# Last stage of a fused two-layer kernel: more blocks done chunk by chunk, a ring of five y tiles, and the output passes spread out

**Trace summary.** How to read it: one execution, slowest core, us unless ns; L and a number is a source line. 1 busy time by engine, 2 the same in 40 slices (tenths; PEclk the granted TensorE clock), 3 DMA queues, 4 the chain that set the end, 5 groups by cost and what they waited for, 6 DMA issues and landing times.

```text
span 2036.9 us, 26150 instructions; the slowest of 8 cores (1994.3 to 2036.9 us)
## 1 busy us (share of the span) xinstructions
PE 1903.8 (93%) x9288; PEld 864.1 (42%) x9288; DVE 1031.0 (51%) x1521; ACT 554.6 (27%) x783; POOL 190.7 (9%) x365
## 2 busy tenths in 40 slices
PE   6999999999998979988999999999999999999970
PEld 2434444444443334433544444444444444444430
DVE  0674456664444457736235555756326555324348
ACT  3433233231322233322133333333112111112020
POOL 3001111110000000010000000000000001111100
PEclk9999999999998989998999999999999999999985
DMA  9959889999999979995369998898437879838964
GB/s 149 170 91 160 133 139 145 147 144 143 184 217 189 204 158 217 231 201 104 86 166 252 251 257 224 241 264 222 107 117 245 268 253 310 265 114 281 323 234 165
DMA packets 118048, 395.72 MB, mean 194 GB/s; under 512 B 13728, under 2 KB 13728, under 8 KB 117152
## 3 DMA queue, kind: packets, MB, share of 16 engines
q0 software_dynamic: 48656, 192.14, 51.9%
q1 hardware_dynamic: 69264, 201.91, 30.6%
HBM read 405.18 MB, written 126.88 MB: 261 GB/s over the span
## 4 chain that ended last, share of the span: by engine, by line
PE 75%; DMA 15%; DVE 6%; issue 2%; ACT 1%; SPq 0%; POOL 0%; DVEq 0%; ACTq 0%; POOLq 0%
PE P_ L513 67%; DMA zr_<-zd 7%; DMA xr_<-yd 2%; DMA out<-xr_ 2%; PE P_ L407 2%; DMA w_<-wA 1%; DMA U_<-xT 1%; PE psE_ L513 1%; PE P_ L523 1%; DMA yd<-xr_ 1%; DVE xr_ L655 1%; DVE U_ L665 1%; ACT sqb_ L876 1%; PE psM_ L530 1%; DVE U_ L662 1%
## 5 line engine op out<-in xcount | busy, mean ns | idle before, releaser
L513 PE MATMUL P_<-U_,w_ 128*128 128x512 bf16 x7808 | 1721.2, 381 | 18.3 <-ACT sqe_ L866 15.9
L513 PEld LDWEIGHTS P_<-U_,w_ 128*128 128x128 bf16 x7808 | 766.4, 98 | 950.2 <-issue 38.8
L601 DVE TENSOR_TENSOR accS_<-accS_,zst_ 128x512 f32<-128x512 f32 x186 | 128.2, 689 | 365.7 <-ACT sqe_ L866 365.4
L865 ACT ACTIVATE zst_<-P_,bis 128x512 bf16<-128x512 f32 x190 | 129.9, 684 | 452.2 <-PE P_ L513 302.4
L866 ACT ACTIVATE sqe_<-P_,bis 128x512 bf16<-128x512 f32 x254 | 173.0, 681 | 0.0
L920 ACT CAST U_<-xr_ 128x1024 bf16<-128x1024 f32 x64 | 66.9, 1045 | 387.7 <-DVE xr_ L655 387.7
L614 DVE TENSOR_TENSOR accQ_<-accQ_,sqe_ 128x512 f32<-128x512 f32 x248 | 169.5, 684 | 0.0
L959 POOL DMA_DIRECT2D w_<-wA x120 | 64.4, 545 | 881.6 <-PE P_ L513 737.4
L865 ACT ACTIVATE U_<-P_,bis 128x512 bf16<-128x512 f32 x64 | 44.0, 687 | 375.8 <-PE P_ L523 324.1
L650 DVE TENSOR_TENSOR zr_<-zr_,mb_ 128x1024 bf16<-128x1024 bf16 x96 | 66.0, 687 | 158.6 <-DMA zr_<-zd 158.0
L655 DVE TENSOR_TENSOR xr_<-xr_,zr_ 128x1024 f32<-128x1024 f32 x96 | 117.6, 1225 | 17.3 <-DVE zr_ L652 17.3
(11 more groups left out here) (94 smaller groups left out, 620.6 us busy)
## 6 DMA issues: line engine op xcount, KB each, us to landing
w_<-wA POOLq DMA_DIRECT2D x120, 512.0 KB, 11.6
w_<-wsF POOLq DMA_DIRECT2D x66, 544.0 KB, 7.1
w_<-wsF POOLq DMA_DIRECT2D x66, 512.0 KB, 8.0
xr_<-xT SPq DMA_DIRECT2D x64, 512.0 KB, 10.8
yd<-xr_ SPq DMA_DIRECT2D x64, 512.0 KB, 8.8
zd<-zst_ SPq DMA_DIRECT2D x96, 256.0 KB, 11.2
zr_<-zd SPq DMA_DIRECT2D x96, 256.0 KB, 10.7
xr_<-yd SPq DMA_DIRECT2D x48, 512.0 KB, 7.9
```

The lines of the kernel that those rows point to most:

```text
L513: m = t.matmul(tgt[:], wt[:, q * 128:(q + 1) * 128], col(U[c], k), start=(k == 0), stop=(k == KT - 1 and kind != "F"))
L601: held(v.tensor_add(tgt, tgt, src))
L865: a.activation(z, bank(n)[:], AF.Identity, bias=b)
```

**Old kernel.**

| what | us |
|---|---|
| median of 3 runs | 2032.73 |
| lowest, highest | 2032.44, 2093.38 |
| profiled execution, own time | 2038.41 |
| its span, slowest core (core 1) | 2036.9 |
| spans of the 8 cores | 1994.3 to 2036.9 |
| TensorE busy, share of the span | 1903.8 (93%) |
| VectorE busy | 1031.0 (51%) |
| ScalarE busy | 554.6 (27%) |
| DMA, mean over the span | 194 GB/s |

**Reference program.**

```python
def _layernorm(x, eps=1e-5):
    m = mean(x, -1); v = var(x, -1)
    return (x - m) / sqrt(v + eps)

# x: (4, 4096, 4096) float32; all weights are 4096 x 4096, biases 4096
def attn(x, weight, bias):
    return einsum('bsi,oi->bso', x, weight) + bias

def ffn(x, W_base, b_base, W_router, lora_A, lora_B):   # E=8 experts, rank R=16, top 2
    xf = x.reshape(-1, d)
    probs = softmax(xf @ W_router.T)
    topk_p, topk_i = top_k(probs, 2)
    topk_p = topk_p / sum(topk_p)
    w = sum(one_hot(topk_i, 8) * topk_p[..., None], axis=1)
    h = einsum('td,erd->ter', xf, lora_A)
    lora_out = einsum('ter,eor,te->to', h, lora_B, w) * 2.0
    return x @ W_base.T + b_base + lora_out.reshape(...)

x = x + _layernorm(attn(_layernorm(x)))
x = x + _layernorm(ffn(_layernorm(x)))
```

**Patch.** Stage 3 does 8 steps with both chunks, then 24 with chunk 2 alone and 24 with chunk 3 alone. The four zst tiles become slices of one tile Z, which in stage 3, where nothing is spilled, gives two more y tiles of the ring: five in place of three, loaded four ahead in place of two. The z loads get an order of their own, two ahead. The groups of chunks 0 and 1 come two a step in steps 1 to 7 and then in three of four steps. The groups of chunk 2 come one a step in steps 33 to 48, where they came two a step in steps 33 to 40. The y loads of chunk 3 are spread over steps 33 to 53, where they came one a step in steps 33 to 48.

```diff
--- before.py
+++ after.py
@@ -22,12 +22,13 @@
 SCALING = 2.0
 
 HPOS = 30
-SKEW = 20
+SKEW = 24
 SAME = 2
 HB = 4
 NRAW = 2 * HB
 NW = 5
 NX = 3
+NX3 = 5
 NZ = 2
 NQ = 2
 
@@ -180,7 +181,9 @@
 
         U = [sb(f"U{c}_", [128, KT * C], BF16) for c in range(4)]
         W = [sb(f"w{i}_", [128, 2176], BF16) for i in range(NW)]
-        zst = [[sb(f"zst{p}{i}_", [128, G2], BF16) for i in range(2)] for p in range(2)]
+        Z = sb("Z_", [128, 4 * G2], BF16)
+        zst = [[Z[:, (2 * p + i) * G2:(2 * p + i + 1) * G2] for i in range(2)]
+               for p in range(2)]
         sqe = [sb(f"sqe{i}_", [128, C], BF16) for i in range(4)]
         accS = [sb(f"accS{p}_", [128, C], F32) for p in range(2)]
         accQ = [sb(f"accQ{p}_", [128, C], F32) for p in range(2)]
@@ -225,8 +228,8 @@
         z_ev = sem("z_ev")
         acc_ok = sem("acc_ok")
         z_out = [sems(f"z_out{p}_", 2) for p in range(2)]
-        xr_in = sems("xr_in", NX)
-        xr_out = sems("xr_out", NX)
+        xr_in = sems("xr_in", NX3)
+        xr_out = sems("xr_out", NX3)
         zr_in = sems("zr_in", NZ)
         y_ok = sem("y_ok")
         bg_a = sem("bg_a")
@@ -302,6 +305,19 @@
         for g in range(NG):
             RING[(4, 2, g)] = len(RING)
 
+        SLOT, used = {}, {}
+        for (s, c, g), r in RING.items():
+            k = r % NX if s < 3 else (r - RING[(3, BG[3][0], 0)]) % NX3
+            SLOT[(s, c, g)] = (k, used.get(k, 0))
+            used[k] = used.get(k, 0) + 1
+        USED_2 = {k: sum(1 for key in SLOT if key[0] < 3 and SLOT[key][0] == k)
+                  for k in range(NX3)}
+
+        def slot(s, c, g):
+
+            k = SLOT[(s, c, g)][0]
+            return xr[k][:] if k < NX else Z[:, (k - NX) * 2 * G2:(k - NX + 1) * 2 * G2].bitcast(F32)
+
         SQ = {}
         for s, pair in ((-1, (0, 1)), (0, (2, 3)), (1, (0, 1)), (2, (2, 3))):
             for c in pair:
@@ -335,13 +351,12 @@
             todo = [(3, c, g) for c in (0, 1) for g in range(NG)]
             at, n = {}, 0
             for ls in range(1, END2):
-                take = 2 if ls < OC - SKEW else 1
+                take = 2 if ls < OC - SKEW else int(ls % 4 != 0)
                 at[ls] = todo[n:n + take]
                 n += take
             assert n >= len(todo)
-            for ls in range(END2 + 1, END2 + 9):
-                g = 2 * (ls - END2 - 1)
-                at[ls] = [(4, 2, g), (4, 2, g + 1)]
+            for g in range(NG):
+                at[END2 + 1 + g] = [(4, 2, g)]
             return at
 
         OUTS = build_outs()
@@ -351,10 +366,7 @@
 
         def y3_at(ls):
 
-            return [ls - END2 - 1] if END2 < ls <= END2 + NG else []
-
-        LAST_LS = STEPS[-1][1]
-        LATE_Y3 = [g for g in range(NG) if g > LAST_LS - END2 - 1]
+            return [g for g in range(NG) if END2 + 1 + g * (SKEW - 2) // NG == ls]
 
         def kept(i):
 
@@ -643,7 +655,8 @@
 
             def ring_y(s, c, g, from_ring):
 
-                r = RING[(s, c, g)]
+                k, nth = SLOT[(s, c, g)]
+                yt = slot(s, c, g)
                 zt = zr[ZR[(s, c, g)] % NZ][:] if from_ring else grp(U[c - 2], g)
                 if from_ring:
                     v.wait_ge(zr_in[ZR[(s, c, g)] % NZ], 16 * (ZR[(s, c, g)] // NZ + 1))
@@ -651,8 +664,8 @@
                 settle()
                 held(v.tensor_mul(two(zt), two(zt), both(ib[c % 2])))
                 settle()
-                v.wait_ge(xr_in[r % NX], 16 * (r // NX + 1))
-                v.tensor_add(xr[r % NX][:], xr[r % NX][:], zt).then_inc(y_ok, 1)
+                v.wait_ge(xr_in[k], 16 * (nth + 1))
+                v.tensor_add(yt, yt, zt).then_inc(y_ok, 1)
 
             def end_y(g):
 
@@ -1037,17 +1050,18 @@
                         y.dma_start(wsF1[oc], W[l % NW][:]).then_inc(w_kept[l % NW], 16)
 
             def load(s, c, g):
-                r = RING[(s, c, g)]
-                if r >= NX:
-                    y.wait_ge(xr_out[r % NX], 16 * (r // NX))
+                k, nth = SLOT[(s, c, g)]
+                if nth > 0:
+                    y.wait_ge(xr_out[k], 16 * nth)
                 src = xd[c, g // 2, :, (g % 2) * G2:(g % 2 + 1) * G2] if s < 3 else yd[c, g]
-                y.dma_start(xr[r % NX][:], src).then_inc(xr_in[r % NX], 16)
-                if s < 4:
-                    z = ZR[(s, c, g)]
-                    if z >= NZ:
-                        y.wait_ge(y_ok, z - NZ + 1)
-                    y.dma_start(zr[z % NZ][:],
-                                zd[0 if s < 3 else 1, c, g]).then_inc(zr_in[z % NZ], 16)
+                y.dma_start(slot(s, c, g), src).then_inc(xr_in[k], 16)
+
+            def load_z(s, c, g):
+                z = ZR[(s, c, g)]
+                if z >= NZ:
+                    y.wait_ge(y_ok, z - NZ + 1)
+                y.dma_start(zr[z % NZ][:],
+                            zd[0 if s < 3 else 1, c, g]).then_inc(zr_in[z % NZ], 16)
 
             def load_y3(g):
                 if g < 8:
@@ -1062,14 +1076,19 @@
                 if s < 3:
                     y.wait_ge(bg_a, SQ[(s, c, g)] + 1)
                 tgt = yd[c, g] if s < 3 else outd[c, g]
-                y.dma_start(tgt, xr[r % NX][:]).then_inc(xr_out[r % NX], 16)
+                y.dma_start(tgt, slot(s, c, g)).then_inc(xr_out[SLOT[(s, c, g)][0]], 16)
 
             def ahead(s, c, g):
-                r = RING[(s, c, g)] + NX - 1
+                r = RING[(s, c, g)] + (NX if s < 3 else NX3) - 1
                 if r < len(RING):
                     s2, c2, g2 = RING_AT[r]
                     if s2 == s or (s, s2) == (3, 4):
                         load(s2, c2, g2)
+                r = RING[(s, c, g)] + NZ
+                if r < len(RING):
+                    s2, c2, g2 = RING_AT[r]
+                    if s2 == s and s2 < 4:
+                        load_z(s2, c2, g2)
 
             y.dma_start(bis[:], bi).then_inc(b_in, 16)
             for i in range(NSTEP):
@@ -1082,9 +1101,12 @@
                             y.wait_ge(z_out[p][k], 16 * (NG // 2) * s)
                     if s == 3:
                         for k in range(NX):
-                            y.wait_ge(xr_out[k], 16 * len(range(k, 4 * NG, NX)))
-                    for g in range(NX - 1):
+                            y.wait_ge(xr_out[k], 16 * USED_2[k])
+                        y.wait_ge(acc_ok, UNITS_BY[i - 1])
+                    for g in range((NX if s < 3 else NX3) - 1):
                         load(s, BG[s][0], g)
+                        if g < NZ:
+                            load_z(s, BG[s][0], g)
                 if s in (1, 2):
                     for c, g in pass1(s, ls):
                         store(s, c, g)
@@ -1097,13 +1119,11 @@
                         load_y3(g)
                 if i + 1 < NSTEP:
                     keep(i + 1)
-            for g in LATE_Y3:
-                load_y3(g)
             for g in range(NG):
                 y.wait_ge(y3_ok, g + 1)
                 y.dma_start(outd[3, g], y3(g)).then_inc(o_out, 16)
-            for k in range(NX):
-                y.wait_ge(xr_out[k], 16 * len(range(k, len(RING), NX)))
+            for k in range(NX3):
+                y.wait_ge(xr_out[k], 16 * used[k])
             y.wait_ge(o_out, 16 * NG)
 
         ZR = {}
```

**Estimate beforehand.** The prediction took TensorE as the bound, at 7.12 us per block of 33 matmuls, so only its lost time and the tail could move. 2032.7 - 8.4 = 2024.3, with some stall left 2025.0 us, range 2019.0 to 2034.0.

**After the run.** About level: a run takes 0.48% less time than it did.

The changed kernel took 0.9952 of the time before, with a 95% interval of 0.9936 to 0.9967: on the 2036.9 us that the slowest core spanned before, that is 9.8 us less (6.7 to 13.0). In 20 executions each the medians were 2032.38 us after and 2040.85 us before. These medians hold some disturbed executions (seven of the 20 after), which the ratio leaves out; without them the median after is 2029.80 us.

What follows compares the result with a forecast made beforehand.

Steps and rivals of the forecast that it cites:

- 8.8 us of TensorE's time are lost in chunk 3's blocks: Last stage, chunk 3's 20 blocks: 152.2 us against 142.4 needed and some 0.9 for statistics; 5.6 of 8.8 lost are eviction waits.
- The clock dip: TensorE in chunk 3's blocks: granted clock fell to 0.93 around the eviction wait, the rest of the 8.8 us; expected to vanish.
- Two groups a step through three tiles made the wait: Chunk 2's last pass: two groups a step through three tiles, store and load in series, caused the 5.6 us eviction wait.
- The chain of a store and then a load for each tile: Ring tiles in chunk 2's last pass: store and load in series, named as part of the cause of the lost time.
- VectorE's wait for y vanishes: Chunk 2's last pass: with one group a step, about 1.4 + 2.6 us per 7.12, and tiles four ahead, the wait goes.
- Four more blocks with their own weights, and steps that ask for more than the queues give, do no harm: Last stage: 4 x 1.08 MB more; 16 crowded steps ask 350 GB/s against 318 to 341, and eight later steps absorb the lag.
- 24 blocks alone don't matter by themselves: Last stage: four more blocks counted only as added weight reloads, 4 x 1.08 MB, with no gain of their own.
- The tail is unchanged: Behind the last block, from 1977.95 us to the end: 59 us of VectorE passes in order, unchanged.
- The sum, 8.4 us less, and 2025.0 us with some stall left: Whole kernel: 2032.7 - 8.4 = 2024.3 us, set to 2025.0 with some stall left.
- the stall that it left for: Unspecified remaining stall, for which the forecast went from 2024.3 to 2025.0 us.
- The feared way to the slower side, starved weights: Crowded steps: at 300 GB/s a step lasts 8.3 us, 16 add 19 us, time 2043; no chance of its own given.

**Why the prediction was right.**

The main cause of the result: before, VectorE's program put two groups of chunk 2's last pass ahead of each block's sums, 13 of its 16 groups waited 2.3 to 6.3 us for y from full DMA queues, and the sums fell so far behind that TensorE stopped for lack of a free PSUM bank (4.81 and 0.83 us on the slowest core) and then ran part of a block at half its clock (2.72 us more). With that pass spread to one group a step TensorE never stops in these blocks. This part alone, one loop of three lines, took 0.9947 of the time before (0.9922 to 0.9972), and the whole change 0.9952 (0.9936 to 0.9967).

- **8.8 us of TensorE's time are lost in chunk 3's blocks, by waits and a slow clock.** Right. Between the statistics matmuls at its two ends the stretch took 150.33 us before and, on the basis of 20 blocks, 141.65 us after: 8.7 us. The parts: waits of 4.81 and 0.83 us, one block of 9.79 in place of 7.07 us behind the longer one, and 0.3 us of overlap between blocks that the two stops broke.
- **The clock dip comes from the wait and goes with it.** Right. The granted clock was 0.93 at 1920 to 1940 us and 0.90 at 1940 to 1960 us before, around the stop, and 1.00 in both after. In finer stretches of before, core 1 (length, busy of PE, PEld, DVE, ACT, POOL; clock, DMA share, GB/s):

```profile
1937.00:1938.00 1.00, 0.00 (x0) 0.00 (x0) 0.90 (x2) 1.00 (x2) 0.00 (x0) 0.51 1.06 432
1938.00:1943.00 5.00, 4.68 (x12) 1.68 (x13) 0.80 (x2) 0.06 (x1) 0.00 (x0) 0.50 0.91 297
...
1944.00:1950.00 6.00, 5.17 (x25) 2.18 (x23) 5.72 (x10) 2.37 (x4) 1.06 (x2) 1.00 0.85 242
```

  The clock fell while TensorE stood (1933.5 to 1938.32 us), was 0.50, that is 1.2 GHz, in the first part of the block behind, and was back at 1.00 from 1944 us on. The Trainium skill, "TensorE: Matmul & The Clock Gate", section "What's actually happening", calls the throttled clock the default, which activity releases; this trace agrees, with a block of 9.79 us, part of it at 1.2 GHz, right behind the wait.
- **Two groups a step through three tiles made the wait.** Right as to the two groups a step; the three tiles' part wasn't tried alone. With one group a step and nothing else changed TensorE's wait was gone on all eight cores, though with three tiles VectorE still waited 48.1 us for y: three tiles alone don't make the wait. With two groups a step and all the rest of the change, five tiles among it, TensorE didn't wait either: two groups a step alone don't make it. There ScalarE's wait for the sums was 25.7 us in place of 51.6. The chain of a store and then a load for each tile, of which the prediction spoke, is in the trace of before: a tile goes round in 22.1 to 24.8 us, so two groups take 15 to 17 us, against 7.12 for a block. With five tiles and two groups a step a group still took 7.4 us once y had to be waited for (7.8 before); the gain there was six groups without a wait in place of two. What the two more tiles give without the other parts of the change stays open.
- **VectorE's wait for y vanishes.** Right for the whole change (57.3 us to 1.8 us), but it isn't what the time hangs on, as the run with one group a step and three tiles shows.
- **Four more blocks with their own weights, and steps that ask for more than the queues give, do no harm.** Right. The DMA share was 0.98 from 1820 to 1920 us, and the weights landed nearly as before. The issues from 1835 to 1935 us of before, core 1 (KB each, median us to landing):

```profile
w_<-wsF POOLq DMA_DIRECT2D x14, 544.0 KB, 9.4
w_<-wsF POOLq DMA_DIRECT2D x14, 512.0 KB, 9.0
out<-xr_ SPq DMA_DIRECT2D x13, 512.0 KB, 10.6
...
U_<-yd SPq DMA_DIRECT2D x6, 512.0 KB, 12.6
```

and of after, core 2:

```profile
w_<-wsF POOLq DMA_DIRECT2D x14, 544.0 KB, 9.5
w_<-wsF POOLq DMA_DIRECT2D x14, 512.0 KB, 9.3
U_<-yd SPq DMA_DIRECT2D x13, 512.0 KB, 17.1
out<-xr_ SPq DMA_DIRECT2D x9, 512.0 KB, 15.7
```

  SyncE's queue became the slower one: stores from the ring's first three tiles land after 15.7 us in place of 10.6, and the loads of chunk 3's y after 17.1 in place of 12.6, where nobody waits for them. The Trainium skill, "DMA: Bandwidth & Descriptors", section "Issuing engines are not separate DMA queues", says that transfers issued by different engines run on the same 16 DMA engines and interleave; the trace agrees in so far as both queues moved data at once. It shows besides that the lengthening fell on SyncE's queue and hardly on GpSimd's, which loads the weights (0.1 and 0.3 us more).
- **24 blocks alone don't matter by themselves.** The prediction gave them no gain, only traffic. Right: with 24 blocks in place of 20 and nothing else changed the kernel took 0.9991 of before (0.9967 to 1.0016), and on the slowest core TensorE's waits of 5.46 and 1.18 us were still there.
- **The tail is unchanged.** Right. From the start of the last eviction to the end of the span it was 59.0 us before (1977.95 to 2036.9) and 58.9 us after (1974.47 to 2033.4).
- **The sum, 8.4 us less, and 2025.0 us with some stall left.** The difference was right: the ratio says 9.8 us (6.7 to 13.0), and the stretch 8.7. The prediction doesn't say why 8.4 was taken and not the 8.8 that it had worked out, and the stall that it left for, 0.7 us, didn't occur. The absolute time was 7.4 us too low against the median of 2032.38. It was set from a median of before of three executions, 2032.73, where 20 have 2040.85. That is an error of the starting level and not of a term; but it put the median of 2032.38 only 1.6 us below the upper end of the range, 2034.0, and that the range still held it is in part luck.

The feared way to the slower side, starved weights, didn't occur: TensorE waited for no weights in the last stage, on any core.

**What to carry to other kernels.**

When an engine that works in order has both background work that waits for DMA and a short task on which TensorE's buffers depend, count how many background waits stand ahead of each short task, and compare the time of that with the time of one block. The buffers between (here four banks and four tiles) hide it for a while, and then it costs all at once. Spreading the background work evenly cost nothing here, and it was enough without more tiles. And where a change has several parts, run the smallest one alone.

**What was not expected of the hardware.**

A stop of TensorE of 4.81 us made the block behind it 2.72 us longer (9.79 against 7.07 us), so over half of the stop again. The price doesn't grow in step with the stop. On the eight cores before, stops of 7.79 and 8.59 us were followed by blocks of 9.84 and 9.57 us, stops of 2.24 and 2.28 us by blocks of 8.75 us, and stops of 0.83 to 1.36 us by blocks of 7.07 us, which cost nothing more. With 24 blocks and nothing else changed, a stop of 3.26 us was followed by a block of 7.07 us too.

With four groups a step, stops of 10.82 and 8.36 us on core 5 were followed by blocks of 10.07 and 10.80 us, and on that core the granted clock stayed at 0.81 at 1940 to 1960 us, with TensorE busy all the time:

```profile
1940.00:1960.00 20.00, 20.00 (x78) 8.27 (x76) 2.59 (x4) 2.54 (x4) 2.64 (x5) 0.81 0.72 262
```

It was 0.81 at 1960 to 1980 us as well, and on core 4, of the same die, from 1920 to 1980 us; on the other six cores it was 0.99 or 1.00 at 1940 to 1960 us. Why is open. It is in part why the stretches of these two cores are the longest, 178.77 and 173.3 us; those of the other six are 164.15 to 170.86 us.
